# Two-layer cross-attention and mixture-of-experts kernel: second experts' gate and up products from high and low parts

### What does this kernel compute?

```python
x = x + L0_xattn(layernorm(x), ctx_1024, ...)
x = x + L0_ffn(layernorm(x), ...)       # 8 experts, top 2, hidden width 512
x = x + L1_xattn(layernorm(x), ctx_1024, ...)
x = x + L1_ffn(layernorm(x), ...)

def L1_xattn(x, content, Wq, bq, Wk, bk, Wv, bv, Wo, bo):
    queries, keys, values = x @ Wq.T + bq, content @ Wk.T + bk, content @ Wv.T + bv
    attn = softmax(einsum('bqc,bkc->bqk', queries, keys) / sqrt(256))
    return (x + einsum('bqk,bkc->bqc', attn, values)) @ Wo.T + bo

def L1_ffn(flat, ...):                   # 32 experts, top 4, hidden width 128
    scores = softmax(flat @ router_w.T + router_bias)
    topk_scores, topk_idx = top_k(scores, 4)
    topk_scores = topk_scores / topk_scores.sum(-1)
    h = silu(einsum('nd,ehd->neh', flat, gate_w)) * einsum('nd,ehd->neh', flat, up_w)
    expert_out = einsum('neh,edh->ned', h, down_w)
    out = (take(expert_out, topk_idx) * topk_scores).sum(1)
    return out + (silu(flat @ sgate_w.T) * (flat @ sup_w.T)) @ sdown_w.T
```

### What does the change do?

The second experts' gate and up products become three float32r products each: high rows by high weights, high by low, low by high. ScalarE writes the rows' high part out of PSUM and VectorE the remainder. The weights' two parts (8 MB each) are made during the first experts, in 64 pieces of 256 columns: SyncE loads a piece, ScalarE rounds it, VectorE subtracts, SyncE stores both parts to DRAM. Both parts are loaded later, the high one from the end of the second attention on, the low one at the start of the second routing. To make room in SBUF, the folded keys and values are stored to DRAM at the end of the first routing and loaded for each sequence by the second attention; the transposed rows are stored by the second attention for each tile and loaded in eight blocks of 512 KB by the last stage, which then also loads the shared expert's down weights. The copy of the transposed rows on ScalarE goes.

```diff
@@ route0_phase, SyncE
+            sp.wait_ge(kv.k_out, len(kv.pieces))
+            sp.dma_start(g.kT1_d, g.kT1[:, :]).then_inc(s_kv, 16)
+            for i in range(2, NB // 2 + 1, 2):
+                at = slice((i - 2) * 2 * D, i * 2 * D)
+                sp.wait_ge(kv.v_out, i)
+                sp.dma_start(g.v1_d[0:LK, at], g.v1[0:LK, at]).then_inc(s_kv, 16)
+            sp.wait_ge(s_kv, 5 * 16)
@@ moe0_phase, SyncE after the late w2 loads
+        PIECES, LATER = E1 * DC * 2 * M1 // D, 2
+            def piece(s):
+                if s.within(PIECES):
+                    p = s.mod(2)
+                    wait(sp, parts_st[p], s.div(2).n * 2 * 16)
+                    sp.dma_start(whole[p][:, :], g.ins["gu"][:, bass.ds(s.n * D, D)]).then_inc(s_whole[p], 16)
+                i = s.shift(-1)
+                if i.within(PIECES):
+                    p = i.mod(2)
+                    sp.wait_ge(rest_done, i.n + 1)
+                    for dst, src in ((g.gu_high_d, high[p]), (g.gu_low_d, whole[p])):
+                        sp.dma_start(dst[:, bass.ds(i.n * D, D)], src[:, :].bitcast(F32)).then_inc(parts_st[p], 16)
+            steps(sp, 4, PIECES, PIECES + 1, 2, piece)
@@ moe0_phase, ScalarE (after the high part of the rows), then VectorE (after the low part)
+                if (i := piece_at(s)) is not None:
+                    p = i.mod(2)
+                    act.wait_ge(s_whole[p], (i.div(2).n + 1) * 16)
+                    act.activation(high[p][:, :], whole[p][:, :], ACT.Copy).then_inc(high_done, 1)
+                if (i := piece_at(s)) is not None:
+                    p = i.mod(2)
+                    dve.wait_ge(high_done, i.n + 1)
+                    dve.tensor_tensor(whole[p][:, :].bitcast(F32R), whole[p][:, :], high[p][:, :], ALU.subtract)\
+                        .then_inc(rest_done, 1)
@@ attention1_phase, SyncE
+            def load_keys(b):
+                sp.dma_start(kT[b.mod(2)][:, :].rearrange("p (c k) -> p c k", c=DC),
+                             g.kT1_d.rearrange("p (c n) -> p c n", c=DC)[:, :, bass.ds(b.n * LK, LK)])\
+                    .then_inc(s_kT[b.mod(2)], 16)
+            def load_values(b):
+                sp.dma_start(v[b.mod(2)][0:LK + 1, :], g.v1_d[:, bass.ds(b.n * D, D)]).then_inc(s_v[b.mod(2)], 16)
...
+                if (t := stage(s, XM + 2)) is not None:
+                    p = t.mod(2)
+                    sp.wait_ge(xm_out, t.n + 1)
+                    sp.dma_start(g.xn4T_d.rearrange("p (c n) -> p c n", c=DC)[:, :, rows(t)],
+                                 xmT[p][:, :].rearrange("p (c n) -> p c n", c=DC)).then_inc(xT_st[p], 16)
@@ attention1_phase, ScalarE
+                if s.loop is None and NT <= s.off < NT + GU_LOADS:
+                    load_gu(act, g, g.gu_high, g.gu_high_d, s.off - NT)
...
-                    act.activation(xmT[p][:, :], ps_m[:, 0:D], ACT.Copy)
-                    act.activation(g.xn4T[:, :].rearrange("p (c n) -> p c n", c=DC)[:, :, rows(t)],
-                                   ps_m[:, 0:D].rearrange("p (c n) -> p c n", c=DC), ACT.Copy).then_inc(xm_out, 1)
+                    wait(act, xT_st[p], t.div(2).n * 16)
+                    act.activation(xmT[p][:, :], ps_m[:, 0:D], ACT.Copy).then_inc(xm_out, 1)
@@ route1_phase, ScalarE
+def load_gu(eng, g, part, source, i):
+    n = E1 * DC * 2 * M1 // GU_LOADS
+    eng.dma_start(part[:, i * n:(i + 1) * n].bitcast(F32), source[:, i * n:(i + 1) * n]).then_inc(g.s_gu, 16)
...
             for i in range(GU_LOADS):
-                act.dma_start(g.gu[:, i * n:(i + 1) * n], g.ins["gu"][:, i * n:(i + 1) * n]).then_inc(s_gu, 16)
+                load_gu(act, g, g.gu_low, g.gu_low_d, i)
@@ moe1_phase, ScalarE, VectorE, TensorE
-                    act.activation(xT[p][:, :], ps_x[p][:, :], ACT.Copy).then_inc(x_out, 1)
+                    act.activation(xT_high[p][:, :], ps_x[p][:, :], ACT.Copy).then_inc(high_out, 1)
...
+                    dve.tensor_tensor(xT_low[p][:, :], ps_x[p][:, :], xT_high[p][:, :], ALU.subtract).then_inc(low_out, 1)
...
-                            at = (k * DC + c) * P
-                            last = pe.matmul(ps_gu[p][:, k * 2 * M1:(k + 1) * 2 * M1], xT[p][:, at:at + P],
-                                             g.gu[:, bass.ds(ex[k] * (DC * 2 * M1) + c * 2 * M1, 2 * M1)],
-                                             start=(c == 0), stop=(c == DC - 1))
+                            tile = slice((k * DC + c) * P, (k * DC + c + 1) * P)
+                            at = bass.ds(ex[k] * (DC * 2 * M1) + c * 2 * M1, 2 * M1)
+                            for x, w in ((xT_high, g.gu_high), (xT_high, g.gu_low), (xT_low, g.gu_high)):
+                                last = pe.matmul(ps_gu[p][:, k * 2 * M1:(k + 1) * 2 * M1], x[p][:, tile], w[:, at],
+                                                 start=(c == 0 and w is g.gu_high and x is xT_high),
+                                                 stop=(c == DC - 1 and x is xT_low))
@@ SharedExpert, called by sum_phase on SyncE
+    def load_rows(self, eng):
+        rows = self.g.xn4T_d.rearrange("p (c n) -> p c n", c=DC)
+        for i, x in enumerate(self.x4):
+            eng.dma_start(x[:, :].rearrange("p (c n) -> p c n", c=DC), rows[:, :, i * 512:(i + 1) * 512])\
+                .then_inc(self.s_x4[i], 16)
+            if i == 0:
+                eng.dma_start(self.sd_w[:, :], self.g.ins["sd"]).then_inc(self.s_sd, 16)
@@ SharedExpert, TensorE
+            if c.mod(4) == 0:
+                pe.wait_ge(self.s_x4[block.n], 16)
...
+            if t.n == 0:
+                pe.wait_ge(self.s_sd, 16)
```

More of the change, by code:

```diff
@@ L1213, in route0_phase @@
         kv = KeysValues(nc, ctx, sem, g, g.bank[5:7], g.bank[7])
-        s_w2, s_beta, s_low, s_vb, r.s_pad = (sem(n) for n in ("w2", "s_beta", "s_low", "s_vb", "s_pad"))
+        g.kT1 = ctx.enter_context(nc.sbuf_tensor("r0_kT1", [P, DC * NB * LK], F32))
+        g.v1 = ctx.enter_context(nc.sbuf_tensor("r0_v1", [P, NB * D], F32))
+        s_w2, s_beta, s_low, s_vb, s_kv, r.s_pad = (sem(n) for n in ("w2", "s_beta", "s_low", "s_vb", "s_kv", "s_pad"))
         LOW = 8
@@ L1293, in moe0_phase @@
         MC = M0 // P
-        xg = [sb(f"xg{i}", [P, D]) for i in range(GB - 1)] + [g.kv[:, DC * NB * LK + NB * D:DC * NB * LK + NB * D + D]]
+        xg = [sb(f"xg{i}", [P, D]) for i in range(GB)]
         y = [g.top_v, g.top_i[:, :].bitcast(F32)]
@@ L1307, in moe0_phase, with piece_at @@
         BEHIND = 6
+        PIECES, LATER = E1 * DC * 2 * M1 // D, 2
+        whole, high = ([sb(f"{n}{i}", [P, D], dt) for i in range(2)] for n, dt in (("whole", F32), ("high", F32R)))
+        s_whole, parts_st = ([sem(f"{n}{i}") for i in range(2)] for n in ("s_whole", "parts_st"))
+        high_done, rest_done = sem("high_done"), sem("rest_done")
+        def piece_at(s):
+            i = s.shift(-LATER)
+            return i if i.within(PIECES) else None
         block = ctx.enter_context(nc.Block())
@@ L1473, in attention1_phase @@
         passed = [sem(f"passed_{n}") for n in ("dve", "pool", "act", "pe")]
+        kT, v = ring("kT", [P, DC * LK]), ring("v", [P, D])
+        s_kT, s_v, xT_st = ([sem(f"{n}{i}") for i in range(2)] for n in ("s_kT", "s_v", "xT_st"))
         lna = LayerNorm(sb, sem, "lna", passed, g.minus_half, 4)
@@ L1515, in _ @@
                 load(At(None, 0, t))
+            for b in range(2):
+                load_keys(At(None, 0, b))
+                load_values(At(None, 0, b))
             for dst, src in ((wo, g.ins["wo1"]), (wr, g.ins["wr1"])):
@@ L1531, in step @@
                     load(t)
+                for skew, s_used, fetch in ((S + 1, s_mm, load_keys), (WO + 1, wo_mm, load_values)):
+                    t = stage(s, skew)
+                    if t is not None and t.mod(2) == 1 and t.div(2).shift(2).within(NB):
+                        sp.wait_ge(s_used, t.n + 1)
+                        fetch(t.div(2).shift(2))
                 if (t := stage(s, WO + 1)) is not None:
@@ L1695, in step @@
                     b = t.div(2)
+                    pe.wait_ge(s_kT[b.mod(2)], (b.div(2).n + 1) * 16)
                     wait(pe, exp_done, t.shift(-1).n)
@@ L1702, in step @@
                         last = pe.matmul(ps_s[t.mod(2)][:, 0:LK], xnT[t.mod(4)][:, c * P:(c + 1) * P],
-                                         g.kT1[:, bass.ds(b.n * LK + c * NB * LK, LK)], start=False, stop=(c == DC - 1))
+                                         kT[b.mod(2)][:, c * LK:(c + 1) * LK], start=False, stop=(c == DC - 1))
                     last.then_inc(s_mm, 1)
@@ L1771, in __init__ @@
         self.s_x3 = [sem(f"s_x3{i}") for i in range(2)]
+        self.x4 = [sb(f"x4{i}", [P, DC * 512]) for i in range(blocks)]
+        self.sd_w = sb("sd_w", [P, MS // P * D])
+        self.s_x4, self.s_sd = [sem(f"s_x4{i}") for i in range(blocks)], sem("s_sd")
         self.ps_g, self.ps_u, self.ps_y = banks
@@ L1788, in tensor @@
```

(29 more changed lines are left out.)

39 lines of the change are left out of this document (20 added, 19 removed).

### Where does the old version spend its time?

How to read it: one execution, slowest core, us unless ns; L and a number is a source line. 1 busy time by engine, 2 the same in 40 slices (tenths; PEclk the granted TensorE clock), 3 DMA queues, 4 the chain that set the end, 5 groups by cost and what they waited for, 6 DMA issues and landing times. The chain is left out here.

```text
span 1524.1 us, 28671 instructions
## 1 busy us (share of the span) xinstructions
PE 1362.3 (89%) x7631; PEld 1039.6 (68%) x7632; DVE 764.5 (50%) x2021; ACT 572.0 (38%) x1282; POOL 646.8 (42%) x873
## 2 busy tenths in 40 slices
PE   7987999997879999999994999479999999897885
PEld 4655777776558888888883777247888887354443
DVE  4864888887723232233233887852333333244454
ACT  2553777776222222222221666253333333100000
POOL 1222565655023333333432554035555552365654
PEclk9997999998889999999997999659999999899997
DMA  2217222223721111111113653525555557243433
GB/s 91 63 34 306 81 87 86 87 89 111 278 83 52 48 52 51 49 54 49 52 45 133 212 177 125 241 97 173 159 159 161 155 153 136 83 130 106 134 118 113
DMA packets 108685, 175.78 MB, mean 115 GB/s; under 512 B 16698, under 2 KB 83275, under 8 KB 105292
## 3 DMA queue, kind: packets, MB, share of 16 engines
q1 hardware_dynamic: 72364, 96.11, 18.5%
q0 software_dynamic: 20736, 56.65, 13.5%
q10 hardware_dynamic: 15520, 22.24, 4.0%
HBM read 115.13 MB, written 59.77 MB: 115 GB/s over the span
## 5 line engine op out<-in xcount | busy, mean ns | idle before, releaser
L1919 POOL DMA_INDIRECT m_xg<-t_xn,token x160 | 151.3, 946 | 165.3 <-DMA t_x<-at_x 65.3
L2081 POOL DMA_INDIRECT su_yg<-t_y,slot x128 | 123.1, 961 | 113.0 <-DVE su_acc L2110 47.8
L2023 PE MATMUL psum<-gu,m_xT 128*128 x640 | 155.5, 387 | 1.2 <-ACT m_xT L1954 1.2
L1440 PE MATMUL psum<-w,m_hT 128*128 x576 | 136.3, 380 | 0.8 <-ACT m_hT L1359 0.8
L1378 DVE TENSOR_TENSOR m_h<-psum,m_h 128x512 f32<-128x512 f32 x72 | 49.7, 691 | 164.1 <-ACT m_h L1353 88.1
L2023 PEld LDWEIGHTS psum<-gu,m_xT 128*128 128x128 f32 x640 | 117.4, 193 | 15.3 <-issue 1.5
L1419 PE MATMUL psum<-w,m_xT_high 128*128 x288 | 120.6, 419 | 0.0
L1419 PE MATMUL psum<-w,m_xT_low 128*128 x288 | 114.6, 398 | 0.0
L1419 PE MATMUL psum<-w_low,m_xT_high 128*128 x288 | 113.9, 395 | 0.0
L1440 PEld LDWEIGHTS psum<-w,m_hT 128*128 128x128 f32 x576 | 103.8, 190 | 12.4 <-issue 1.2
L1982 DVE TENSOR_TENSOR m_h<-psum,m_sg 128x256 f32<-128x256 f32 x80 | 33.9, 424 | 148.6 <-ACT m_sg L1961 111.6
(11 more groups left out here) (287 smaller groups left out, 3102.1 us busy)
## 6 DMA issues: line engine op xcount, KB each, us to landing
t_y<-m_y SPq DMA_DIRECT2D x80, 256.0 KB
w<-in_w SPq DMA_DIRECT2D x8, 1024.0 KB
t_x<-at_x SPq DMA_DIRECT2D x64, 128.0 KB, 1.8
t_w_low<-at_low ACTq DMA_DIRECT2D x64, 128.0 KB, 1.7
w_low<-t_w_low SPq DMA_DIRECT2D x8, 1024.0 KB, 13.2
at_yg<-t_y SPq DMA_DIRECT2D x32, 256.0 KB, 2.8
gu<-in_gu ACTq DMA_DIRECT2D x8, 1024.0 KB, 12.6
w<-in_x SPq DMA_DIRECT2D x16, 256.0 KB, 2.7
```

Source lines behind the costliest of these rows:

```text
L1440: last = pe.matmul(ps_y[:, 0:D], hT[:, c * P:(c + 1) * P], g.w2[:, bass.ds(ex * (MC * D) + c * D, D)], start=(c == 0), stop=(c == MC - 1))
L1919: pool.indirect_dma_start(out=xg[p][:, k * D:(k + 1) * D], out_offset=None, in_=g.xn4, in_offset=bass.IndirectOffsetOnAxis(ap=g.token[:, a ...
L2023: last = pe.matmul(ps_gu[p][:, k * 2 * M1:(k + 1) * 2 * M1], xT[p][:, at:at + P], g.gu[:, bass.ds(ex[k] * (DC * 2 * M1) + c * 2 * M1, 2 * ...
L2081: pool.indirect_dma_start(out=yg[p][k][:, :], out_offset=None, in_=g.y1, in_offset=bass.IndirectOffsetOnAxis(ap=g.slot[:, at:at + 1], axis ...
```

### How fast was the old version?

| what | value |
|---|---|
| time before, median of 3 | 1519.1 us (1518.67 to 1527.07) |
| the profiled execution's own time | 1525.84 us |
| its span | 1524.1 us |
| TensorE matmul (PE) busy | 1362.3 us, 89% |
| TensorE weight load (PEld) busy | 1039.6 us, 68% |
| VectorE (DVE) busy | 764.5 us, 50% |
| ScalarE (ACT) busy | 572.0 us, 38% |
| GpSimd (POOL) busy | 646.8 us, 42% |
| mean granted TensorE clock | 0.941 |

### What happened to the run time?

Slower: a run takes 3.0% more time than it did.

The changed kernel takes 1566.12 us in the median (1556.68 to 1578.31) beside 1518.63 us of the kernel before (1512.05 to 1529.81). The ratio is 1.0305, with a 95% interval of 1.0268 to 1.0341: slower by 3%, where 1507 us were forecast. The span of the profiled execution is 1570.6 us instead of 1524.1, and its mean granted clock of TensorE 0.926 instead of 0.941.

The account below looks back on a forecast made before the run. The prediction took TensorE to bound both expert stages. From 1519 us it took 18 off for shorter products and added 4 for the last stage's start and 2 for stores and loads: 1507 us, range 1490 to 1532.

Parts of the forecast that it names:

- Nothing else is moved that sets an end: Whole kernel: beyond the terms of 18, 4 and 2 us, the change moves nothing that sets an end; no further time added.
- the 2 us term: On the path: storing keys and values, the parts' first pieces and the two 8 MB loads may add 2 us in sum.
- The product term: Second experts: twelve float32r products take 1.50 us a pair instead of about 1.73; 80 pairs give 18 us less.
- a shorter product in the second experts shortens the stage directly: Second experts: TensorE, busy 187.92 of 190 us, bounds the stage, so the 18 us saved on products come off it.
- VectorE's extra subtraction fits: Second experts: VectorE is busy only 62.21 of 190 us, so its added subtraction fits; no time added.
- The parting of the weights costs nothing in the first experts: First experts: 64 pieces fall to ScalarE and VectorE, busy only 106.81 and 110.31 of 380 us, and cost nothing.
- The last stage's start, 4 us: Last stage: its first product, after a 5.07 us wait, now also waits for a 512 KB block, an estimated 4 us.
- The strongest way to a slower kernel: Second experts: 256 columns do not hide 188 ns weight loads; 42 us more over 80 pairs, time about 1567 us.

### Why was the prediction wrong?

The forecast was 1507 us; the kernel takes 1566.12, against 1518.63 before, a ratio of 1.0305 (1.0268 to 1.0341). The sum had 18 us off for the second experts' products, 4 us on for the last stage's start and 2 us on for storing keys and values, the first pieces of the weights' parts and the two 8 MB loads; the stores of the transposed rows had no term. By the profiles, of the 59 us between forecast and result the second attention makes up 26.5 and the second experts 25 (7.3 longer instead of 18 shorter).

1. **"Nothing else is moved that sets an end": this step failed, and what it left out is the main cause of the slower kernel.** The second attention grew from 127.3 to 153.8 us, 26.5 of the 46.5 us between the profiled spans. Two things that the change put there did it. The transposed rows used to be copied to their place in SBUF beside a buffer for the logits; now only the copy in one of two buffers is left, and ScalarE waits 26 times, 49.5 us in all, until the store from that buffer has landed. SyncE issues the store a median 4.9 us after the copy, behind waits for other tiles; it lands 2.5 us later, and TensorE's logits wait for the next copy. And the eight 1 MB loads of the high part run in the tail of the same stage, where the DMA share went from 0.30 to 0.81, stores of plain rows landed after a median 3.6 us instead of 1.8, and TensorE's mean granted clock went from 1.00 to 0.56. With four buffers attention took 142.3 us and the kernel 1552.4; with four buffers and without those loads attention took 128.7 us and the kernel 1539.3. The first of these removed 11.5 us, the second 13.6. With two buffers and the loads moved to the routing, attention took 142.5 us, but ScalarE's issue of sixteen loads in a row made routing 13 us longer. So the stores that had no price cost 11.5 us, and the 2 us term, which held the loads, was too small: they alone cost 11 to 14 us. What both cost was not transfer time on the path but buffers that came free too late. How much of the tail's loss is the lower clock, which came with TensorE's idle time, no run tells apart.

   The Trainium skill ("DMA: Bandwidth & Descriptors", section "Queues, rings and completion order") states that each DMA engine serves the queue rows it has work for in turn, packet by packet. The traces fit this but show no single turn: with four buffers the tail's stores of plain rows landed 5.4 us after their issue (median of five) while another queue brought the 1 MB loads, and after 1.9 us (median of six) without the loads; the last seven logits took 32.7 and 19.4 us.

2. **The product term was right: twelve products take 1.51 us a pair** (1.50 forecast, 1.73 before). **That the stage gets shorter by it ("a shorter product in the second experts shortens the stage directly") was the second step that failed.** The stage went from 278.9 to 286.2 us, not to 261. TensorE was busy 187.92 of 190 us before, and 180.17 after: two other delays, which TensorE's work had covered, came to light. First, while GpSimd issues gathers, the other engines act late on TensorE's finished work: in the changed kernel ScalarE's silu starts 2 us or more late in 27 of 75 pairs. The delay is in the kernel before too, on ScalarE's copy of the transposes, in 30 of 75 pairs. Rows that SyncE loaded plainly in place of the gathers left no start later than 0.12 us and brought the stage from 286.2 to 263.4 us and the kernel to 1535.9; TensorE's waits for the rows themselves did not fall (19.8 us, and 21.4 with plain loads). Second, TensorE's queue loads two expert numbers into registers ahead of the transposes, a median 305 ns each; in front of the transposes TensorE was idle for 39.0 us without a wait that the profile shows, for 2.3 us before the change and for 5.3 us with these loads left out. With plain loads and without the register loads the stage took 250.8 us and the kernel 1523.5. With the register loads alone left out the stage took 281.8 us, 1.0 us below the lowest of four kernels with the same experts (282.8 to 286.2). So the gain on TensorE was there; the stage was no longer bound by it. How much the kernel before would gain from plain loads was not tried.

3. **That VectorE's extra subtraction fits: right in busy time, not shown to be free.** VectorE is busy 93.79 of 190 us. With the subtraction left out the stage took 278.7 us, as long as before the change, and the kernel 1566.4, no less. So beside the gathers it may make the stage 4 to 8 us longer (four kernels with the subtraction and everything else in the stage as changed took 282.8 to 286.2), but it is not what withheld the 18 us: with the register loads left out as well the stage still took 275.4, and with plain loads and no register loads it fell to 250.8 with the subtraction in place.

4. **The parting of the weights costs nothing in the first experts: right.** TensorE's busy time there is 374.42 of 380 us, 374.44 before, and the second attention starts 1.6 us later.

5. **The last stage's start, 4 us: right.** The gap ahead of its first product grew from 5.5 to 9.4 us.

6. **The strongest way to a slower kernel did not happen.** It was that weight loads of 188 ns would not be hidden, with 1567 us. The loads are that long (median 190 ns), but the products follow each other every 0.12 us. That the time came out near 1567 us is chance: it came from attention and from the gathers.

What stays open: the last stage, up to the start of TensorE's last product, took 222.6 instead of 216.4 us. It has taken 207.9 to 222.6 us in kernels whose code for it is the changed one, so at most a part of these 6.2 us belongs to the change. One profile of a stage is no better than that, and the shares of attention stand on differences larger than its own spread (151.8 to 158.6 us in six kernels with both the two buffers and the loads in it).

### What carries over to other kernels?

When a value moves from SBUF to DRAM, do not price the bytes: ask who refills the buffer, when the store is issued in its queue's program order, and whether buffers times the distance of two tiles covers that and the landing. When the busiest engine gets less work, list what that work had covered (late signals, register loads, the chain through the other engines) before counting the saved time as gain. And if an engine is relieved in a stage that is 99% busy, expect the next limit close behind: here there were two, one of them worth at most 4 us until the other was gone and 13 us after.

### What was not expected of the hardware?

- float32r products with 256 columns follow each other every 0.12 us although the weight load of each takes 190 ns (median): consecutive loads overlap (in the trace they start 0.12 us apart). Twelve take 1.51 us where eight float32 records took 1.73.
- While GpSimd issues indirect DMAs back to back (0.95 us each, 0.30 us apart), the other engines start late on work that TensorE has ended: in the changed kernel, with mostly two in a row, ScalarE's silu 2.3 us and VectorE's copy of the down products about 2.0 us, each in some pairs only; in the kernel before, with four in a row, ScalarE's copy of the transposes 2.1 to 2.4 us in about every second pair, some 1.1 us after the end of the fourth. With plain loads from SyncE these starts come after 0.04 us on ScalarE and 0.13 us on VectorE (medians). That removing the gathers removes the delay is shown; by which path they hold the signals is not, nor whether GpSimd's issuing or the kind of transfer does it.
- A 128 KB store of transposed rows takes 2.1 us at the least from issue to landing and 2.5 in the median; among 1 MB loads of another queue, with four buffers, the two whose landing the trace has took 5.4 and 7.3 us, and five stores of plain rows of the same size 4.3 to 7.9. The Trainium skill ("DMA: Bandwidth & Descriptors", section "Anatomy of one DMA — SWDGE (gpsimd) path") puts about 2.0 us of a DMA down to a fixed cost, most of it the receipt of the write. That is for transfers that GpSimd issues; these stores go through SyncE's queue, where the minimum of 2.1 us is near it, but stores of plain rows of the same 128 KB landed in 1.7 us at the least.
- Sixteen loads of 1 MB, issued in a row from ScalarE's queue, took 18.5 us to issue (the first eight 4.18, the rest 14.30), and ScalarE stood idle for 20.58 us until its next instruction, right behind them.
